# Transposing gathered feature pairs behind batches of sums, up to two at a time

### What is the reference?

```python
e = jnp.stack([tbl_f[ids[:, f]] for f in range(32)], axis=1)   # 1024 x 32 x 64
z = jnp.sum(e, axis=-1)
xi, xj = e[:, II, :], e[:, JJ, :]                              # all i < j
outer = jnp.einsum('bpd,pde,bpe->bp', xi, kernels, xj)
h = jnp.concatenate([z, outer, dense_ctx], axis=1)             # 32 + 496 + 16 = 544
h = jnp.maximum(h @ W_top1 + b_top1, 0.0)
h = jnp.maximum(h @ W_top2 + b_top2, 0.0)
y = h @ W_top3
```

### What does the change do?

Up to the eighth pair nothing changes. From the ninth on a pair is put into the plan only behind a batch of sums, or where the next unit lacks a pair. Up to two gathered pairs of one block go together: four transposes into the two halves of `xt_ps`, and one copy by VectorE. ScalarE sums the pairs one by one as before, in the new places.

```diff
+    SINGLE_PAIRS = 8
...
+        def gathered(n):
+            return n < PAIRS and now >= FIRST + EVERY * (n + 1) and units >= (n // NF - 1) * S
+
+        def transpose(most):
+            nonlocal now, pairs, due
+            n = 0
+            while n < most and gathered(pairs + n) and (n == 0 or (pairs + n) % NF > 0):
+                n += 1
+            if n > 0:
+                plan.append(("pairs", (pairs, n)))
+                pairs += n
+                now += PAIR * n
+                due += pairs % NF == 0
...
-            if pairs < PAIRS and now >= FIRST + EVERY * (pairs + 1) and units >= (pairs // NF - 1) * S:
-                plan.append(("pair", pairs))
-                pairs += 1
-                now += PAIR
-                due += pairs % NF == 0
+            if pairs < SINGLE_PAIRS and gathered(pairs):
+                transpose(1)
             elif pairs_needed(units) <= pairs:
...
                 if batches < len(BATCHES) and units - SUM_LAG >= A_ROUND * (BATCHES[batches][-1] + 1):
                     sum_batch()
 
+                    if pairs >= SINGLE_PAIRS:
+                        transpose(2)
+
                     if summed < due:
                         plan.append(("embedding sums", summed))
                         summed += 1
                         now += PAIR
+            elif gathered(pairs):
+                transpose(2)
             else:
                 now = max(now, FIRST + EVERY * (pairs + 1))
...
+                if what == "pairs":
+                    b, m = pair_m(s[0] + s[1] - 1)
+                    dve.wait_ge(s_xt, s[0] + s[1])
+                    nc.vector.tensor_copy(x2_of(b)[:, m:m + s[1], :].rearrange("p n b -> p (n b)"),
+                                          xt_ps[:, 0:s[1] * W]).then_inc(s_x2, s[1])
...
+            def transpose_pairs(n, count, blocks_summed):
                 if n > 0:
 
                     pe.wait_ge(s_x2, n)
                     if blocks_summed > 0:
                         pe.wait_ge(s_zout, z_done(blocks_summed - 1, None))
...
+                for k in range(count):
+                    b, m = pair_m(n + k)
+                    pe.wait_ge(s_gather[(n + k) % X_SLOTS], GATHERED * ((n + k) // X_SLOTS + 1))
+                    for c in range(CHUNKS):
+
+                        at = (count - 1 - k) * W + c * PART
+                        last = nc.tensor.transpose(xt_ps[:, at:at + PART],
+                                                   x_nat[:, b % X_BLOCKS, c, 2 * D * m:2 * D * m + 2 * D], ident[:, :])
+                last.then_inc(s_xt, count)
```

More of the change, by code:

```diff
@@ L371, in evict, with embedding_sums_of @@
                     nc.scalar.activation(dst[:, n, cols(h)], bank(q), RELU, bias=bias[:, n:n + 1]).then_inc(s_hact, 1)
-            for what, n in plan:
[L374 to L388, removed]
+            def embedding_sums_of(n):
+                b, m = pair_m(n)
+                act.wait_ge(s_gather[n % X_SLOTS], GATHERED * (n // X_SLOTS + 1))
+                if b > 1:
+                    act.wait_ge(s_xsumt, b - 1)
+                if n > 1:
+                    act.wait_ge(s_xsum, n - 1)
+                for c in range(CHUNKS):
+                    for f in range(2 * m, 2 * m + 2):
+                        last = nc.scalar.activation(x_junk[:, n % 2, c, f % 2, :],
+                                                    x_nat[:, b % X_BLOCKS, c, D * f:D * f + D], COPY,
+                                                    accum_out=x_sums[:, b % 2, c, f:f + 1])
+                last.then_inc(s_xsum, 1)
+            for what, n in plan:
+                if what == "pairs":
+                    for p in range(n[0], n[0] + n[1]):
+                        embedding_sums_of(p)
                 elif what == "other":
@@ L634, in _ @@
             for what, n in plan:
-                if what == "pair":
-                    pair(n, blocks_summed)
-                    pairs_done = n + 1
+                if what == "pairs":
+                    transpose_pairs(*n, blocks_summed)
+                    pairs_done = sum(n)
                 elif what == "unit":
```

### Where does the old version spend its time?

The page is one execution under the profiler, slowest core; times in us unless marked ns, Lnnn a source line. Parts: engine busy times, 40 slices in busy tenths (PEclk is TensorE's granted clock), DMA queues, the critical chain, the costliest instruction groups (busy, mean ns, idle before and its releaser), DMA issues.

```text
span 460.8 us, 9786 instructions
## 1 busy us (share of the span) xinstructions
PE 422.0 (92%) x2880; PEld 227.8 (49%) x2880; DVE 325.6 (71%) x333; ACT 332.5 (72%) x2600; POOL 242.3 (53%) x261
## 2 busy tenths in 40 slices
PE   0376999899999999999999799999999999999997
PEld 0144455555555555545656356446645564644432
DVE  2156788779879988879789689878798788820011
ACT  2229798899769997997499789994897799701101
POOL 6777777777777777777777777777000000000000
DMA  4444544112222311111111111111000000000000
GB/s 153 128 117 120 164 119 131 28 29 50 49 50 53 97 26 28 29 28 27 28 26 30 28 26 28 30 28 28 4 2 1 1 2 2 0 2 0 0 0 0
DMA packets 12215, 19.52 MB, mean 42 GB/s; under 512 B 5090, under 2 KB 5218, under 8 KB 12163
## 3 DMA queue, kind: packets, MB, share of 16 engines
q0 software_dynamic: 8192, 8.40, 10.0%
q1 hardware_dynamic: 3682, 10.36, 6.8%
q10 hardware_dynamic: 288, 0.13, 0.2%
HBM read 18.88 MB, written 0.00 MB: 41 GB/s over the span
## 4 chain that ended last, share of the span: by engine, by line
PE 65%; ACT 24%; issue 3%; DVE 3%; POOL 3%; DMA 1%; DVEq 0%; ACTq 0%
PE t_ps L530 26%; ACT prod_nat L416 20%; PE z_ps L549 14%; PE t_ps L518 8%; PE t_ps L602 4%; ACT x_junk L385 4%; POOL x_nat L353 3%; PE t_ps L615 3%; PE xt_ps L499 3%; PE z_ps L560 2%; PE xt_ps L602 2%; DVE prod_nat L457 1%; PE t_ps L532 1%; DVE prod L473 1%; PE z_ps L602 1%
## 5 line engine op out<-in xcount | busy, mean ns | idle before, releaser
L353 POOL DMA_INDIRECT x_nat<-in_tbl,ids_all x256 | 241.8, 945 | 79.0 <-issue 75.3
L416 ACT ACTIVATE prod_nat<-prod_nat 128x64 f32<-128x64 f32 x1024 | 244.8, 240 | 11.8 <-DVE prod_nat L457 11.1
L473 DVE TENSOR_TENSOR prod<-t_ps,x 128x1024 f32<-128x1024 f32 x176 | 206.1, 1214 | 22.3 <-PE t_ps L532 22.3
L530 PE MATMUL t_ps<-x,k_sb 64*128 64x256 f32 x768 | 192.8, 391 | 8.1 <-DVE x L444 4.1
L416 ACT ACTIVATION_READ_ACCUMULATOR prod_nat<-prod_nat 128x1 f32 x1024 | 191.3, 187 | 0.0
L532 PE MATMUL t_ps<-x,k_sb 64*128 64x256 f32 x704 | 178.2, 391 | 0.0
L530 PEld LDWEIGHTS t_ps<-x,k_sb 64*128 64x128 f32 x768 | 138.8, 189 | 57.7 <-issue 39.4
L532 PEld LDWEIGHTS t_ps<-x,k_sb 64*128 64x128 f32 x704 | 126.6, 189 | 0.0
L457 DVE TENSOR_TENSOR prod_nat<-t_ps,x_nat 128x1024 f32<-128x1024 f32 x64 | 77.2, 1217 | 24.8 <-PE t_ps L518 14.0
L549 PE MATMUL z_ps<-prod,select 128*32 128x512 f32 x768 | 92.4, 598 | 0.0
L385 ACT ACTIVATE x_junk<-x_nat 128x64 f32<-128x64 f32 x256 | 61.4, 241 | 27.8 <-DMA x_nat<-in_tbl,ids_all 27.6
(11 more groups left out here) (41 smaller groups left out, 141.8 us busy)
## 6 DMA issues: line engine op xcount, KB each, us to landing
k_sb<-in_kmat SPq DMA_DIRECT2D x16, 512.0 KB, 3.5
x_nat<-in_tbl,ids_all POOLq DMA_INDIRECT x256, 2.5
w_sb<-in_w SPq DMA_DIRECT2D x4, 256.0 KB
w_sb<-in_w SPq DMA_DIRECT2D x1, 512.0 KB
w_sb<-in_w SPq DMA_DIRECT2D x2, 128.0 KB
z_sb<-in_dense_t SPq DMA_DIRECT2D x2, 64.0 KB
ids_all<-in_ids ACTq DMA_DIRECT2D x1, 96.0 KB, 3.9
ids_all<-in_ids ACTq DMA_DIRECT2D x1, 32.0 KB, 1.8
```

Source lines behind the costliest of these rows:

```text
L353: nc.gpsimd.indirect_dma_start(x_nat[:, b % X_BLOCKS, c, D * f:D * f + D], None, tables[f], bass.IndirectOffsetOnAxis(ap=ids_all[:, at:at ...
L416: last = nc.scalar.activation(part, part, COPY, accum_out=z_nat[:, gen % 2, c, k % SUB, row:row + 1])
L473: last = nc.vector.tensor_tensor(dst[:, :, at:at + n, :], src[:, :, at:at + n, :], xj, ALU.mult)
L530: nc.tensor.matmul(t_ps[:, s % T_SLOTS, j * W:j * W + W], k_sb[0:D, at], x2_of(b)[0:D, a, :], start=True, stop=True)
```

### How fast was the old version?

| | before |
|---|---|
| time, median of 3 runs | 465.16 us (464.74 to 468.87) |
| the profiled execution's own time | 462.73 us |
| its span | 460.8 us |
| TensorE matmuls (PE) busy | 422.0 us, 92% |
| VectorE (DVE) busy | 325.6 us, 71% |
| ScalarE (ACT) busy | 332.5 us, 72% |
| GpSimd (POOL) busy | 242.3 us, 53% |
| chain that ended last | PE 65%, ACT 24%, issue 3%, DVE 3%, POOL 3% |
| transposes of pairs, line 499 | 128 matmuls, 308 ns mean |
| copies of pairs, line 444 | 64, 417 ns mean |
| sums of pairs on ScalarE, line 385 | 256, 241 ns mean |

### Faster or slower?

Change in run time: +1.6%.

The kernel after takes 472.91 us (median of 6 runs, 472.81 to 475.13), the kernel before 465.10 us beside it (6 runs, 462.61 to 468.87). The ratio is 1.0158, with a 95% interval of 1.012 to 1.0197: slower by 1.6%, outside the range that was given, on the side that had the chance of 0.15.

What follows compares the result with a forecast made beforehand. The prediction took TensorE to bound the kernel, with ScalarE not far behind: about 7 us gained less 4 us of added waits, about 3 us net, from 465.2 to about 462 us; it predicted 461.5 us, between 455.5 and 467.

Steps and rivals of the forecast that it cites:

- the side that had the chance of 0.15: Whole kernel: slower than before by over 1%; faster by over 1% had 0.40, within 1% had 0.45.
- a gain of 7 us: On TensorE: about 28 of 56 pairs leave the places between units, 5.6 us, and 14 doubles save 1.4 us.
- a cost of 4 us: At the four blocks' embedding sums, now directly behind the last pair: TensorE waits about 1 us more each for ScalarE.
- TensorE bounds the kernel where the change acts: Between 160 and 240 us: TensorE works 78.58 of 80.00 us, ScalarE 68.49, so time taken off TensorE counts if ScalarE follows.
- put VectorE's copies off the path: On VectorE: joined copies of pairs save busy time that is off the path; no size given.
- a double saves another 0.1 us: Where two pairs go at once: they share the remaining switch, 0.1 us for each of an estimated 14, 1.4 us.
- The way to the other side that was named: At four embedding sums: ScalarE's backlog is a whole round of reductions, 4 us or more each, 16 us, giving 474 us; 0.15.

### Why was the prediction wrong?

The forecast was 461.5 us, between 455.5 and 467 us, from a gain of 7 us less a cost of 4 us (the sum itself comes to 462.2 us); the kernel took 472.91 us, 7.8 us above the 465.10 us of the kernel before.

The main cause of the loss: in the first block of samples, two pairs of features that used to be transposed two units of work ahead of their use are now transposed directly ahead of the unit that needs them, because no batch of sums lies between. TensorE then waits for VectorE's copy behind VectorE's queue, 1.87 and 2.18 us, and runs at half clock for some 3.4 us behind each wait. With the ninth to eleventh pair put back alone, the kernel took 465.72 us instead of 472.91, a ratio of 1.0008 to the kernel before; with the change kept in the first block alone it took 474.22 us (1.0156), and in the other three blocks alone 462.93 us (0.995).

Point by point:

- "TensorE bounds the kernel where the change acts." Nearly right for the stretch that it was read from, 160 to 240 us. But the change acts from 45 us on, in the first block, where units wait for pairs as they arrive. The prediction took its one window from the middle of the run and let it stand for all 56 pairs. This is the step that failed: it priced a pair by what it costs TensorE, put VectorE's copies off the path, and did not ask at what time a copy is needed. A term is missing from the sum. It measured 2.4 and 2.7 us at the two units, with 1.6 and 1.4 us of half clock behind them, 8.15 us; the two pairs no longer stand at their old places, which gives 1.09 us back, so 7.1 us net in the profiled executions, and 7.2 us between medians. (The other 2.0 us of the 9.0 at unit 25 were there at unit 13 already, most of them from the half-clock stretch from 47.4 us, ahead of which the order of work is the same in both kernels.)
- A pair between units costs TensorE 0.57 us, one behind a batch 0.37 us, and a double saves another 0.1 us, 7 us in all. Right as a count of TensorE's own work, and larger than was said: 29 of the 48 pairs of blocks 2 to 4 stood between units, and 17 doubles at 0.58 us and 14 singles at 0.37 us now do what took 29 times 0.57 and 19 times 0.37 us, so 15.0 instead of 23.6 us. Less than that reached the end: outside the steps across the embedding sums the kernel after gained 1.35 us from unit 48 to 98, 0.91 us from 100 to 152 and 0.40 us from 153 to 204, 2.7 us in all. Some of the rest lies in those steps. Much of it VectorE holds back, and the profile's list of waits hardly shows that. A unit needs its third of `t_ps` free, that is, VectorE's multiplication of the unit three before it done. Of the 157 units from 48 to 204, 43 start about 0.15 us behind the end of that multiplication in the kernel after and 17 in the kernel before (computed from the two traces). With no pair between units TensorE goes through a unit in 0.86 us, where VectorE's multiplication takes 1.22 us, gets ahead, and stops for VectorE at the units just ahead of a batch. Between units 48 and 98 of the kernel after the list has no wait of TensorE at all, for ScalarE or another; the short stops lie under the ends of the matmuls ahead of them. So here too TensorE alone was not the bound.
- The embedding sums directly behind the last pair make TensorE wait about 1 us more at each of four places, 4 us. Near in size, by luck in part. TensorE's waits at these sums were 1.98, 0, 2.00 and 0 us in the kernel before and 2.65, 1.42, 1.82 and 0.94 us in the kernel after, and the last of them was for VectorE's copy and not for ScalarE. The step across them grew by 2.1 us in block 1 (units 40 to 48, 14.67 to 16.80 us, half clock included), by 1.8 us in block 2 (98 to 100) and by 1.5 us in block 4 (204 to 208), the pairs that moved into these steps included. In block 3 it shrank by 1.1 us (152 to 153, 6.58 to 5.50 us), because a second wait of 0.97 us that the kernel before had there is gone. Together 4.4 us.
- The sum without the missing term, 2.7 us gained and 4.4 us lost, is a loss of under 2 us. The run with the ninth to eleventh pair put back agrees: its ratio to the kernel before was 1.0008, with an interval of 0.997 to 1.0045.
- The way to the other side that was named, ScalarE's backlog at the four places adding 16 us, gave nearly the right time (474 us) by the wrong mechanism. That cost was 4.4 us.
- The half clock wasn't in the prediction. The kernel before was read from an execution at full clock throughout, so nothing in it warned of the price of a new wait: a wait of 2 us cost up to 4 us.

The late pairs are not the only thing that can be changed to win the time back. With the whole change and only the embedding sums a batch later, the kernel took 464.58 us (0.995), with both late pairs' waits still in it: that removes the waits of 6.8 us at the sums, of which the kernel before has 4.0 us itself. With both the first sixteen pairs where they were and the embedding sums of blocks 2 to 4 a batch later it took 458.92 us, a ratio of 0.9828, and part of this gain is again a wait of the kernel before, in block 3. Kept outside the first block alone, the change gains 0.5%.

### What carries over to other kernels?

Before work is gathered into groups to save an engine's switches, find who consumes each piece and how early it is made today. Where slack is less than the other engines' queue, a later place turns into a wait: here 1.9 us, of which only 0.42 us was the copy itself. Price a delay in every stage of a kernel, the start-up above all, and not in its steady state alone. And a new wait on TensorE can cost about twice its length, when the clock falls behind it: 1.87 us of wait, and 1.6 us more in the work behind it. Where one engine is nearly full, look also at how far it may run ahead of the next one: here three units' room in `t_ps` turned much of the time taken off TensorE into stops for VectorE.

### What did the hardware show that was not expected?

Behind short waits of TensorE the clock was at half: from 57.7 us on, where a wait of 1.87 us ends, from 71.3 us, in the last 0.4 us of the wait of 2.18 us, and from 102.1 us, in the last 0.3 us of the wait of 2.65 us. It doesn't happen every time. The wait of about 1.4 us for the eighth pair's copy was followed by half clock in the profiled execution of after and by full clock in that of before, with the same order of work; the two waits of 2.0 us for ScalarE's sums in the kernel before were followed by full clock; and with the eleventh pair's wait alone left, so was that wait of 2.18 us. What decides it is not shown.

This scatter goes with the spread of the kernel's time. In the 32 executions of before beside the experiments, the two with a mean granted clock of 1.000 took 462.6 and 462.8 us, those with 0.993 mostly 464.6 to 465.3 us, those with 0.989 from 466.7 us up. The kernel after had 0.982 to 0.986 in all of its six.

Between a 64-row matmul and a full-height transpose TensorE spent about 0.1 us more: starts are 0.31 us apart across it (55.03 to 55.34 us in the timeline of after) where two 64-row steps are 0.22 us apart. The Trainium skill, "TensorEngine Tiling (Array Packing)", under "Key Properties", says that a change of tiling mode drains the engine; the extra 0.09 us between the two starts fits that, though no run tried another cause.
